# Twelve idle products ahead of the last layer of a graph network, and its first five edge groups one by one

## The chip, the cores and the metric

The kernel runs on one core of one Trainium2 chip. The metric is the device time of one execution in microseconds (us). The cores' engines have their own instruction streams and meet through semaphores: TensorE (PE: products and transposes, into PSUM), VectorE (DVE), ScalarE (ACT), GpSimd (POOL) and SyncE (SP). ScalarE, SyncE and GpSimd also issue DMAs.

## The reference, cut to what matters

50,000 nodes with 128 features, 25,000 edges sorted by destination. Three graph convolutions, a residual and a layer norm, then a typed convolution with mean, and once more a residual and a layer norm:

```python
def conv(h, i):                       # layers 0, 1, 2
    msg = h[src] * edge_weight[:, None]
    agg = segment_sum(msg, dst, N)
    return agg @ W_rel[i] + b_rel[i] + h @ W_root[i]
h = relu(conv(x, 0)); h = relu(conv(h, 1)); h = conv(h, 2)
x = layernorm(x + h)
# the last layer, "layer 3" below
for g in range(3):
    mask = (edge_type // 10 == g)
    msg += mask[:, None] * (x[src] @ W[g] + b[g])
out = segment_sum(msg, dst, N) / max(degree, 1)
x = layernorm(x + relu(out))
```

## The kernel before, in words

Edges come in 49 groups of 4 x 128, nodes in 98 groups of 4 x 128; a step of the loop does one edge group and two node groups, 49 steps a layer. The four layers run one after the other (l = 0 to 3), since each gathers rows that the one before has written.

What a group of edges goes through in layer 3: GpSimd gathers its 512 rows into `gather_ring` (L640, four indirect DMAs); TensorE transposes them into `ps_edge_t` (L1189, `edge_transposes`); ScalarE copies that to `edge_t` (L1352, `edge_copy`); TensorE multiplies with the three typed weights (L1212) and adds the bias (L1214, `edge_products`), two 128-row tiles of the group to each half of the buffers `ps_pair`; VectorE keeps for each edge the product of its own type (L950, `take_grade`, two predicated copies a half); ScalarE scales by one over the degree into `edge_out` (L1364, `scale_rows`) and issues the DMA to `edge_rows` (L1383, `write_edges`). `edge_t` and `ps_edge_t` have two buffers each, `gather_ring` and `edge_out` four.

What a group of nodes goes through there: SyncE loads the windows of edge rows that point to it (L543); VectorE builds the placement matrix (L915); TensorE multiplies the two into `ps_node` (L1248); VectorE adds the residual (L1028) and takes statistics (L982, L993); ScalarE normalises (L1454) and issues the store (L1467).

Each engine runs its list in the order in which it is written; the list is fixed in the program by hand. The loop's step m needs edge groups up to m + 1 written, and has five groups (`lead(3)` is 5) done ahead of it. That is the opening of a layer, which the change touches. On TensorE it was, for l = 3: transposes 0, then for k = 0 to 4 transposes k + 1 and products k. On ScalarE: copy 0, then for k = 0 to 4 copy k + 1, scaling of both halves of k, write k. TensorE begins a layer when the sums of the layer before are done (`s_lnsum`), and its transposes wait for the gather. A copy by ScalarE waits for its transposes alone, a product for its copy, a scaling for VectorE's copies of its half, and these for the products of that half. A gather of group k + 4 waits for the copy of group k.

Of the kernel before, what the change touches and what calls it, by code (L numbers as in the profile page):

```python
# [29 lines left out]
LAYERS = 3  # L30
# [15 lines left out]
BODY = 4  # L46
# [15 lines left out]
def nth(n, back=0):  # L62

    return n + 1 - back + CREDIT
# [108 lines left out]
def passes_edges(l):  # L173

    return 0 < l < LAYERS
# [7 lines left out]
def first_halves(l):  # L183

    return HALVES if l == LAYERS else (range(NG), range(0))


def lead(l):

    return LEAD + 1 if l == LAYERS else LEAD  # L190
# [32 lines left out]
def gnn_kernel(nc, x, x_t, src, dst, dst_sorted, dst_lanes, dst_rows, dst_runs, etype, weight, w_rel, b_rel, w_root, w_typed, b_typed, out):  # L223
# [14 lines left out]
    with ExitStack() as ctx:  # L238
# [17 lines left out]
        ident = sb("ident", [P, P])  # L256
# [6 lines left out]
        iota_row = sb("iota_row", [P, GD])  # L263
# [877 lines left out]
        def _(pe):  # L1141
# [35 lines left out]
                                  start=False, stop=True).then_inc(s_prod, 1)  # L1177

            def fast():
                def edge_transposes(l, k):  # L1180

                    if k.outside(EDGE_GROUPS):
                        return
                    n = worked(l, k)

                    pe.wait_ge(s_gathered[k.slot(4)], 16 * NG * k.uses(4, EDGE_GROUPS, l))
                    pe.wait_ge(s_edge_te, nth(n, 2))
                    for j in range(NG):
                        op = pe.transpose(ps_edge_t[k.slot(2)][:, j * P:(j + 1) * P],  # L1189
                                          gather_ring[:, k.slot(4), j, 0:D], ident[:, :])  # L1190
                    op.then_inc(s_edge_t, 1)

                def edge_products(l, k, tiles):


                    if not tiles or k.outside(EDGE_GROUPS):
                        return
                    n = worked(l, k)
                    pe.wait_ge(s_edge_te, nth(n))
                    if l < LAYERS:  # L1200
                        pe.wait_ge(s_edge_out, nth(n, 2))
                        for j in tiles:
                            op = pe.matmul(ps_edge_out[k.slot(2)][:, j * D:(j + 1) * D],  # L1203
                                           edge_t[:, k.slot(2), j * P:(j + 1) * P], rel_w[:, l, :],
                                           start=True, stop=True)
                        op.then_inc(s_edge_p, 1)
                        return
                    if not (isinstance(k.n, int) and k.n == 0):
                        pe.wait_ge(s_scaled, pair(k, tiles[0] // 2) - 1)
                    for j in tiles:  # L1210
                        bank = typed_bank(j)
                        pe.matmul(bank, edge_t[:, k.slot(2), j * P:(j + 1) * P],  # L1212
                                  typed_w[:, :, :].rearrange("p a b -> p (a b)"), start=True, stop=False)
                        op = pe.matmul(bank, bias_ones[0:BIAS_PARTS, :], bias_parts[0:BIAS_PARTS, :],  # L1214
                                       start=False, stop=True)
                    op.then_inc(s_typed_p, 1)
# [55 lines left out]
                for l in range(LAYERS + 1):  # L1272
                    if l:

                        pe.wait_ge(s_next, nth(l * NGP - 1))
                        if l < LAYERS:
                            pe.wait_ge(s_rows, nth(l * NGP - 1))
                        else:
                            pe.wait_ge(s_lnsum, nth(NGP - 1))
                            pe.wait_ge(s_bias, 1)  # L1280
                        pe.wait_ge(s_edge_out, nth(EDGE_GROUPS - 1))
                    if l == 2:
                        pe.wait_ge(s_shared, 32)
                        for j in range(NG):
                            op = pe.transpose(ps_edge_t[0][:, j * EDGE_GROUPS:(j + 1) * EDGE_GROUPS],
                                              share_rows[:, :, j], ident[0:EDGE_GROUPS, 0:EDGE_GROUPS])
                        op.then_inc(s_share_t, 1)
                    edges_here = not passes_edges(l)
                    if edges_here:
                        edge_transposes(l, At(0, 0, BODY))  # L1290
                    for k in range(lead(l) if edges_here else 0):
                        edge_transposes(l, At(0, k + 1, BODY))
                        for tiles in first_halves(l):
                            edge_products(l, At(0, k, BODY), tiles)

                    def step(m):

                        for b, tiles in enumerate(first_halves(l)):
                            g = first_group(m).plus(b)
                            if l == LAYERS:  # L1300
                                nodes(l, g)
                            if b and edges_here:
                                edge_transposes(l, m.plus(lead(l) + 1))
                            if edges_here:
                                edge_products(l, m.plus(lead(l)), tiles)
                            if l < LAYERS:
                                nodes(l, g)
                            transposes_back(l, g.plus(-1))

                    walk(pe, step)  # L1310
# [9 lines left out]
        def _(act):  # L1320
# [17 lines left out]
            def fast():  # L1338
# [130 lines left out]
                for l in range(LAYERS + 1):  # L1469
                    if l:  # L1470

                        for b in range(4):
                            act.wait_ge(s_win[b], 16 * THIRDS.count * l * count(b, 4, NGP))

                        for b in range(2):
                            act.wait_ge(s_spill[b], 16 * (1 + spills(l, b)))
                    if l:
                        for m in FIRST_SPILLED:
                            load_features(l, At((m + 1) // BODY, (m + 1) % BODY, BODY))
                    else:  # L1480
                        load_features(l, At(0, 0, BODY))
                    if l == LAYERS - 1:
                        for m in range(2):
                            load_residual(l, At(0, m, BODY))

                        act.wait_ge(s_share_t, 1)
                    if not passes_edges(l):
                        edge_copy(l, At(0, 0, BODY))
                    for k in range(lead(l)):
                        if not passes_edges(l):  # L1490
                            edge_copy(l, At(0, k + 1, BODY))
                        for h in range(2):
                            scale_rows(l, At(0, k, BODY), h)
                        write_edges(l, At(0, k, BODY))

                    def step(m):

                        for b, tiles in enumerate(first_halves(l)):
                            g = first_group(m).plus(b)
                            deviation(l, g.plus(-3))  # L1500
                            if l < LAYERS:
                                features(l, g.plus(-1))
                            if not b and l < LAYERS - 1:
                                store(l, m.plus(-2))
                            if not b:
                                if not (l and isinstance(m.n, int) and m.n in FIRST_SPILLED):
                                    load_features(l, m.plus(1))
                                if not (l < LAYERS and isinstance(m.n, int) and m.n == 0):
                                    load_residual(l, m.plus(1))
                            if b:  # L1510
                                if l < LAYERS:
                                    write_edges(l, m.plus(lead(l)))
                                if not passes_edges(l):
                                    edge_copy(l, m.plus(lead(l) + 1))
                            normalise(l, g.plus(-4))
                            if not (isinstance(m.n, int) and m.n == 0 and b == 0):
                                scale_rows(l, m.plus(lead(l) if b else lead(l) - 1), 1 - b)
                            if b and l >= LAYERS - 1:
                                store(l, m.plus(-2))
                            if not b:  # L1520
                                spill_step(l, m.plus(-1))
                                if l == LAYERS and not (isinstance(m.n, int) and m.n < 1):
                                    write_edges(l, m.plus(lead(l) - 1))

                    walk(act, step)
# [52 lines left out]
```

## Time and profile before

| | us |
|---|---|
| median of three runs | 1434.2 |
| lowest, highest | 1427.37, 1436.67 |
| profiled execution | 1430.08 |
| its span | 1428.2 |
| TensorE products busy | 1191.2 |
| VectorE busy | 992.3 |
| ScalarE busy | 742.8 |
| GpSimd busy | 837.8 |

The profile is of one execution. Shares of the whole mix stages with different limits, so the table only gives the size of things; which wait ends last must be read in a stretch of the timeline. Layer 3 begins at about 1026 us in the span and lasts to its end.

### The profile page before, as it was taken

The numbers are of one execution on the slowest core, as the hardware profiler recorded it, in microseconds if no ns is written. First come the engines' busy times: TensorE is split into PE (matmuls) and PEld (weight loads), VectorE is DVE, ScalarE is ACT, GpSimd is POOL, SyncE is SP. The second block draws the span as 40 slices with busy tenths as digits, with TensorE's granted clock in tenths as the row PEclk, the third lists the DMA queues.
The fourth block names the chain that finished last, engine by engine and source line by source line (L and its number), as shares of the span: only waits on it lengthen the run. The fifth ranks groups of instructions, "written<-read, shape, count | busy, mean of one in ns | idle before, by whom it ended". The sixth has DMA issues, their size and how long they took to land.

```text
span 1428.2 us, 33519 instructions
## 1 busy us (share of the span) xinstructions
PE 1191.2 (83%) x6476; PEld 862.2 (60%) x6476; DVE 992.3 (69%) x3893; ACT 742.8 (52%) x1690; POOL 837.8 (59%) x1153
## 2 busy tenths in 40 slices
PE   0699999999859999888468888777569999999994
PEld 0588888878647888666355555555325555555554
DVE  2466666556555656444359999888618999999997
ACT  0244445322114545212148888777724777777777
POOL 5776666653077777752377677652077766666620
PEclk9899999999969999999779999999879999999995
DMA  3699999999958888999779999999536776679996
GB/s 72 176 293 303 306 296 307 320 345 370 319 155 272 274 277 281 350 360 382 260 221 337 343 342 347 349 372 369 211 93 174 212 211 206 206 221 283 291 281 208
DMA packets 290185, 392.63 MB, mean 275 GB/s; under 512 B 43159, under 2 KB 202519, under 8 KB 290091
## 3 DMA queue, kind: packets, MB, share of 16 engines
q10 hardware_dynamic: 84240, 256.17, 48.4%
q1 hardware_dynamic: 180538, 83.68, 22.1%
q0 software_dynamic: 25312, 51.78, 13.4%
q8 instruction: 28, 0.46, 0.1%
q14 instruction: 67, 0.54, 0.1%
HBM read 216.49 MB, written 174.97 MB: 274 GB/s over the span
## 4 chain that ended last, share of the span: by engine, by line
PE 31%; DVE 18%; DMA 17%; issue 14%; ACT 6%; POOL 5%; ACTq 3%; SPq 3%; DVEq 1%; POOLq 0%
PE ps_node L1244 9%; PE ps_node L1235 9%; PE ps_pair L1267 8%; DVE ln_stats L982 6%; DMA feat_t<-spill 5%; POOL gather_ring L640 4%; DMA feat_t<-in_x_t 3%; ACT kept L1454 3%; DVE ps_pair L950 3%; DVE ln_mv L993 3%; DVE place L915 2%; DMA edge_rows<-edge_out 2%; PE ps_pair L1203 2%; ACT rows L1454 2%; DMA win<-edge_rows 2%
## 5 line engine op out<-in xcount | busy, mean ns | idle before, releaser
L640 POOL DMA_INDIRECT gather_ring<-h,src_ring x588 | 568.6, 967 | 222.2 <-issue 161.6
L1244 PEld LDWEIGHTS ps_node<-place,win 128*128 128x128 f32 x1764 | 289.5, 195 | 202.9 <-issue 183.7
L1397 ACT ACTIVATE next_t<-ps_node,rel_bt 128x512 f32<-128x512 f32 x294 | 200.5, 682 | 402.5 <-PE ps_node L1244 313.9
L1244 PE MATMUL ps_node<-place,win 128*128 128x171 f32 (+1 forms) x1764 | 315.5, 315 | 48.9 <-DMA win<-plain_rows 48.0
L924 DVE TENSOR_SCALAR place<-iota_row,window_node,window_weight 128x171 f32<-128x171 f32 (+1 forms) x882 | 283.5, 377 | 0.4
L963 DVE COPY rows<-ps_pair 128x512 f32<-128x512 f32 x196 | 135.5, 691 | 206.2 <-PE ps_pair L1267 199.8
L1454 ACT ACTIVATE rows<-resid,ln_shift,ln_rstd 128x128 f32<-128x128 f32 x544 | 222.6, 481 | 17.1 <-issue 17.0
L640 POOL DMA_INDIRECT gather_ring<-in_x,src_ring x196 | 186.8, 953 | 72.3 <-issue 63.6
L1235 PE MATMUL ps_node<-feat_t,root_w 128*128 128x512 f32 x348 | 185.3, 615 | 41.2 <-DMA feat_t<-spill 32.9
L1267 PE MATMUL ps_pair<-rel_w,next_t 128*128 128x128 f32 x1568 | 207.8, 276 | 3.8 <-ACT next_t L1397 3.8
L1267 PEld LDWEIGHTS ps_pair<-rel_w,next_t 128*128 128x128 f32 x1568 | 197.3, 192 | 4.7 <-ACT next_t L1397 4.6
L1212 PE MATMUL ps_pair<-typed_w,edge_t 128*128 128x384 f32 x392 | 170.9, 518 | 0.0
L982 DVE BATCH_NORM_STATS2 ln_stats<-resid 128x6 f32<-128x128 f32 x784 | 169.2, 278 | 0.1
L1248 PE MATMUL ps_node<-win,place 112*128 112x128 f32 x784 | 120.2, 299 | 28.3 <-DVE place L915 28.3
L627 POOL COPY src_ring<-src_tab 128x4 int32 (+1 forms) x196 | 41.7, 213 | 153.6 <-DMA h<-rows 133.9
L1248 PEld LDWEIGHTS ps_node<-win,place 112*128 112x128 f32 x784 | 101.4, 202 | 49.5 <-DVE place L915 28.9
L1235 PE MATMUL ps_node<-kept,root_w 128*128 (+1 forms) x240 | 127.9, 615 | 0.8 <-issue 0.8
L1437 ACT ACTIVATE ln_std<-ln_mv,eps_col 128x4 f32<-128x4 f32 x196 | 57.7, 294 | 114.3 <-DVE ln_mv L993 102.1
L950 DVE COPY_PREDICATED ps_pair<-taken,ps_pair 128x256 f32<-128x256 int32 x196 | 83.3, 425 | 47.3 <-PE ps_pair L1214 37.8
L1454 ACT ACTIVATE kept<-resid,ln_shift,ln_rstd 128x128 f32 (+1 forms) x240 | 98.6, 482 | 8.2 <-issue 3.3
L969 DVE TENSOR_TENSOR resid<-ps_pair,resid 128x512 f32<-128x512 f32 x98 | 67.3, 686 | 49.0 <-PE ps_pair L1269 46.8
L1352 ACT ACTIVATE edge_t<-ps_edge_t 128x512 f32<-128x512 f32 x98 | 58.4, 597 | 65.7 <-PE ps_edge_t L1189 40.7
(111 smaller groups left out, 1121.6 us busy)
## 6 DMA issues: line engine op xcount, KB each, us to landing
h<-rows ACTq DMA_DIRECT2D x117, 512.0 KB
win<-plain_rows SPq DMA_DIRECT2D x588, 64.0 KB
edge_rows<-edge_out ACTq DMA_DIRECT2D x98, 264.0 KB
feat_t<-in_x_t ACTq DMA_DIRECT2D x49, 512.0 KB
plain_rows<-gather_ring ACTq DMA_DIRECT2D x98, 256.0 KB
resid<-in_x ACTq DMA_DIRECT2D x49, 512.0 KB
out_x<-rows ACTq DMA_DIRECT2D x49, 512.0 KB
win<-edge_rows SPq DMA_DIRECT2D x392, 57.8 KB
```

The source lines that it names most:

```text
L640: pool.indirect_dma_start(out=gather_ring[:, k.slot(4), j, 0:D], out_offset=None, in_=h_tabs[l][:, :], in_offset=bass.IndirectOffsetOnAxis ...
L924: op = dve.tensor_scalar(place[:, at, lo:hi], iota_row[:, 0:hi - lo], window_node[:, col], window_weight[:, col], ALU.is_equal, ALU.mult)
L950: dve.copy_predicated(typed_rows(h, 0), mask, typed_rows(h, t)).then_inc(s_second if t == 1 else s_third, 1)
L963: dve.tensor_copy(rows[:, m_slot, half, :], ps_rows[g.slot(2)][:, :].rearrange("p (j d) -> p j d", j=NG)).then_inc(s_rows, 1)
L982: op = dve.bn_stats(ln_stats[:, b, j, :], pre[:, step_of(g).slot(4), NG * g.slot(2) + j, :])
L1212: pe.matmul(bank, edge_t[:, k.slot(2), j * P:(j + 1) * P], typed_w[:, :, :].rearrange("p a b -> p (a b)"), start=True, stop=False)
L1235: pe.matmul(bank[:, :], root_w[:, l, :], feats_g, start=True, stop=False)
L1244: op = pe.matmul(bank[:, lo:hi], rows_j[:, 0:D], place_j, start=False, stop=(j == kind.count - 1))
L1248: op = pe.matmul(bank[:, j * D:(j + 1) * D], place_j, rows_j[:, 0:D], start=True, stop=True)
L1267: op = pe.matmul(to, of, rel_w[:, l + 1, :], start=True, stop=True)
L1397: act.activation(next_t[:, g.slot(4), :], ps_node[b][:, :], func, bias=rel_bt[:, l:l + 1]).then_inc(s_next, 1)
L1454: op = act.activation(to, pre[:, m.slot(4), NG * g.slot(2) + j, :], ACT.Identity, bias=ln_shift[:, b, j:j + 1], scale=ln_rstd[:, b, j:j + 1])
```

## The change

Ahead of layer 3 TensorE now issues 12 products of the identity with a row of numbers, 128x512 each, into `ps_edge_t[1]`; nothing reads them. The opening's order for l = 3 becomes, on TensorE: for k = 0 to 4 transposes k and products k, then transposes 5. On ScalarE: for k = 0 to 4 copy k, scaling of k, write k, then copy 5. Layers 0 to 2 and all loops keep their order.

```diff
+WARM = 12
...
+                def stay_warm():
+
+                    for _ in range(WARM):
+                        pe.matmul(ps_edge_t[1][:, :], ident[:, :], iota_row[:, :], start=True, stop=True)
...
-                    if edges_here:
+                    if l == LAYERS:
+                        stay_warm()
+                    elif edges_here:
                         edge_transposes(l, At(0, 0, BODY))
                     for k in range(lead(l) if edges_here else 0):
-                        edge_transposes(l, At(0, k + 1, BODY))
+                        edge_transposes(l, At(0, k + (l < LAYERS), BODY))
                         for tiles in first_halves(l):
                             edge_products(l, At(0, k, BODY), tiles)
+                    if l == LAYERS:
+                        edge_transposes(l, At(0, lead(l), BODY))
...
-                    if not passes_edges(l):
+                    if l == 0:
                         edge_copy(l, At(0, 0, BODY))
                     for k in range(lead(l)):
                         if not passes_edges(l):
-                            edge_copy(l, At(0, k + 1, BODY))
+                            edge_copy(l, At(0, k + (l == 0), BODY))
                         for h in range(2):
                             scale_rows(l, At(0, k, BODY), h)
                         write_edges(l, At(0, k, BODY))
+                    if l == LAYERS:
+                        edge_copy(l, At(0, lead(l), BODY))
```

TensorE, from the last transposes of layer 2 to those of the third edge group; the number behind a buffer's name says which of two it is. Before:

```order
L1269 MATMUL ps_pair1<-ident,next_t 128x128 x8
L1189 MATMUL ps_edge_t0<-ident,gather_ring 128x128 x4
L1189 MATMUL ps_edge_t1<-ident,gather_ring 128x128 x4
L1212 MATMUL ps_pair0<-typed_w,edge_t 128x384
L1214 MATMUL ps_pair0<-bias_parts,bias_ones 128x384
```

With the change (its lines stand 8 lower in the file):

```order
L1277 MATMUL ps_pair1<-ident,next_t 128x128 x8
L1186 MATMUL ps_edge_t1<-iota_row,ident 128x512 x12
L1197 MATMUL ps_edge_t0<-ident,gather_ring 128x128 x4
L1220 MATMUL ps_pair0<-typed_w,edge_t 128x384
L1222 MATMUL ps_pair0<-bias_parts,bias_ones 128x384
```

The 12 products stand in front, and the products of group 0 no longer stand behind the transposes of group 1.

ScalarE, the first groups of layer 3. Before:

```order
L1352 ACTIVATE edge_t<-ps_edge_t0 128x512
L1352 ACTIVATE edge_t<-ps_edge_t1 128x512
L1364 ACTIVATE edge_out<-ps_pair0,share 128x128 x2
L1364 ACTIVATE edge_out<-ps_pair1,share 128x128 x2
L1383 DMA edge_rows<-edge_out 128x528
L1352 ACTIVATE edge_t<-ps_edge_t0 128x512
L1364 ACTIVATE edge_out<-ps_pair0,share 128x128 x2
```

With the change:

```order
L1364 ACTIVATE edge_t<-ps_edge_t0 128x512
L1376 ACTIVATE edge_out<-ps_pair0,share 128x128 x2
L1376 ACTIVATE edge_out<-ps_pair1,share 128x128 x2
L1395 DMA edge_rows<-edge_out 128x528
L1364 ACTIVATE edge_t<-ps_edge_t1 128x512
L1376 ACTIVATE edge_out<-ps_pair0,share 128x128 x2
```

The copy of group 1 (`edge_t` from `ps_edge_t1`) stood ahead of the scaling of group 0 and now stands behind its scaling and its write; so it is for each of the five groups.

## Rows read from the trace of the kernel before

**Rows 1.** The page: span, busy time of each engine, granted clock in 40 slices.
```profile
span 1428.2 us, 33519 instructions
PE 1191.2 (83%) x6476; PEld 862.2 (60%) x6476; DVE 992.3 (69%) x3893; ACT 742.8 (52%) x1690; POOL 837.8 (59%) x1153
PEclk9899999999969999999779999999879999999995
```
**Rows 2.** Busy time by stretch: start:end, length, PE, PEld, DVE, ACT, POOL, clock, DMA share, GB/s.
```profile
1033.00:1053.00 20.00, 7.61 (x19) 3.34 (x19) 0.86 (x2) 1.72 (x4) 14.80 (x24) 0.56 0.17 44
...
1200.00:1300.00 100.00, 93.77 (x448) 52.91 (x448) 94.41 (x393) 73.80 (x209) 64.24 (x96) 1.00 0.75 224
```
**Rows 3.** Timeline from layer 2 to 3: start, length, engine, line, work, idle before.
```profile
1023.93 0.66 PE L1269 MATMUL ps_pair<-ident,next_t 128*128 128x128 f32 x4 [1.26 <-ACT next_t L1397]
...
1025.02 0.69 DVE L969 TENSOR_TENSOR resid<-ps_pair,resid 128x512 f32<-128x512 f32 x1
...
1030.96 0.34 ACTq L1467 DMA_DIRECT2D h<-rows  x1
...
1038.62 0.95 POOL L640 DMA_INDIRECT gather_ring<-h,src_ring  x1 [0.30 <-issue]
...
1041.37 1.09 PE L1189 MATMUL ps_edge_t<-ident,gather_ring 128*128 128x128 f32 x4 [16.78 <-DMA gather_ring<-h,src_ring]
...
1042.57 0.60 ACT L1352 ACTIVATE edge_t<-ps_edge_t 128x512 f32<-128x512 f32 x1 [11.64 <-PE ps_edge_t L1189]
...
1046.47 1.12 PE L1189 MATMUL ps_edge_t<-ident,gather_ring 128*128 128x128 f32 x4 [4.02 <-DMA gather_ring<-h,src_ring]
```
**Rows 4.** Timeline, products of group 0: the first two tiles and the last bias.
```profile
1047.38 1.49 PE L1212 MATMUL ps_pair<-typed_w,edge_t 128*128 128x384 f32 x2
...
1049.23 1.65 PE L1212 MATMUL ps_pair<-typed_w,edge_t 128*128 128x384 f32 x2
...
1053.02 0.33 PE L1214 MATMUL ps_pair<-bias_parts,bias_ones 3*128 3x384 bf16 x1
```
**Rows 5.** Timeline, products of group 2 and what follows their last one.
```profile
1058.60 0.81 PE L1212 MATMUL ps_pair<-typed_w,edge_t 128*128 128x384 f32 x2
...
1062.67 0.33 PE L1214 MATMUL ps_pair<-bias_parts,bias_ones 3*128 3x384 bf16 x1
...
1063.13 1.00 DVE L950 COPY_PREDICATED ps_pair<-taken,ps_pair 128x256 f32<-128x256 int32 x2 [1.21 <-PE ps_pair L1214]
...
1064.17 0.62 ACT L1364 ACTIVATE edge_out<-ps_pair,share 128x128 f32<-128x128 f32 x2 [1.59 <-DVE ps_pair L950]
...
1064.83 0.34 ACTq L1383 DMA_DIRECT2D edge_rows<-edge_out  x1
...
1065.27 0.60 ACT L1352 ACTIVATE edge_t<-ps_edge_t 128x512 f32<-128x512 f32 x1 [0.47 <-ACT edge_out L1364]
```
**Rows 6.** Timeline, end of the opening: transposes 5, last bias of group 4, loop's first step.
```profile
1068.68 0.66 PE L1189 MATMUL ps_edge_t<-ident,gather_ring 128*128 128x128 f32 x4 [0.86 <-DMA gather_ring<-h,src_ring]
...
1073.24 0.33 PE L1214 MATMUL ps_pair<-bias_parts,bias_ones 3*128 3x384 bf16 x1
...
1074.62 1.43 DVE L915 SCALAR_TENSOR_TENSOR place<-win,third_base,iota_row 112x512 f32<-112x512 f32 x2
...
1075.53 1.13 PE L1248 MATMUL ps_node<-win,place 112*128 112x128 f32 x8 [1.96 <-DVE place L915]
```
**Rows 7.** Timeline of TensorE: first work after longer gaps, the gap in brackets.
```profile
50.05 0.66 PE L1189 MATMUL ps_edge_t<-ident,gather_ring 128*128 128x128 f32 x4 [4.32 <-DMA gather_ring<-in_x,src_ring]
...
415.19 1.45 PE L1267 MATMUL ps_pair<-rel_w,next_t 128*128 128x128 f32 x8 [2.17 <-ACT next_t L1397]
...
939.73 1.13 PE L1235 MATMUL ps_node<-feat_t,root_w 128*128 128x512 f32 x2 [3.53 <-DMA feat_t<-spill]
...
958.93 1.12 PE L1235 MATMUL ps_node<-feat_t,root_w 128*128 128x512 f32 x2 [2.19 <-DMA feat_t<-spill]
...
1016.41 1.82 PE L1235 MATMUL ps_node<-feat_t,root_w 128*128 128x512 f32 x2 [2.24 <-ACT next_t L1397]
...
1393.45 1.13 PE L1248 MATMUL ps_node<-win,place 112*128 112x128 f32 x8 [2.32 <-DVE place L915]
```

## The prediction

> **What bounds the kernel now.** I read the page first, then the busy times by stretch, then the timeline around the one place that the change touches: the start of layer 3, the last one. The page gives a span of 1428.2 us in an execution of 1430.08 us, with VectorE at 69% and TensorE at 83% of it [rows 1]; no engine bounds the whole, so each stage must be read apart. In the steady part of layer 3 VectorE is busy 94.41 of 100 us and TensorE 93.77, at full granted clock [rows 2]. There the loop runs at the pace of these two, and whatever delays its first step comes out whole at the end: nothing later waits for something that a late start would make ready. So the only question is when the first step of layer 3 starts, before and after.
>
> Before, the opening of layer 3 is thin: 7.61 us of TensorE in the first 20 us, and a granted clock of 0.56 [rows 2]. Layer 2's last sum ends on VectorE at 1025.71 (1025.02 + 0.69), the last store of its rows is issued at 1030.96, and the gathers of layer 3 follow, since they read those rows [rows 3]. The four gathers of group 0 are issued by 1039.57, its transposes (T0) run at 1041.37, those of group 1 (T1) at 1046.47 [rows 3]. Write P0 to P4 for the products of the five groups that go ahead of the first step. P0 stands behind T1 on TensorE, so it begins only at 1047.38, at the lower clock, and ends at 1053.35 (1053.02 + 0.33): 5.97 us [rows 4]. P2 takes 4.40 us at the full clock, 1058.60 to 1063.00 [rows 5]. T5 waits for its gather until 1068.68, and P4 behind it ends at 1073.57; VectorE takes P4's last grades, builds the first placement at 1074.62, and the first node product of the loop starts at 1075.53, which is 1.96 us after P4's end [rows 6]. That start is the mark that everything is compared with.
>
> **The change, part by part.** *The 12 products.* They wait for what T0 used to wait for except the gather, so they start at about 1025.8. The nearest row of the same shape (128x128 against 128x512) takes 1.12 us a product at the full clock and 1.82 at the lower [rows 7]: 13.4 or 21.8 us, so they end at 1039.2 or 1047.6. The clock is still full when they start (the transposes of 1023.93 take 0.66 us for four [rows 3], T0 1.09), so I take 13.4. They then lie wholly in the wait for group 0's gather, with 2.2 us to spare, and cost nothing. Were they at the lower clock throughout, T0 would come 6.2 us late. Nothing reads them, and the buffer that they write is next written by T1, behind them on the same engine.
>
> *P0 earlier.* T0 at 1041.37 stays, since the gather sets it. It ends at 1042.0 at full clock (1042.5 at the lower), ScalarE's copy starts 0.11 later and takes 0.60 [rows 3], and P0 can start at 1042.8, 4.6 us ahead of before. This is the whole of the gain.
>
> *The chain behind each group.* Here the change costs. Before, ScalarE copied the transposes of group k+1 ahead of scaling group k, so that copy ran under the products and TensorE had its next operand ready. Now ScalarE's queue has the copy of group k+1 behind the scaling and the write of group k. The scaling of the second half needs VectorE's grades, and these need the last product of group k. So between the end of one P and the start of the next stand, from group 2's own rows [rows 5]: 0.13 us to VectorE, 1.00 for two predicated copies, 0.04 to ScalarE, 0.62 for two scalings, 0.48 until the copy (the DMA issue of 0.34 is in it), 0.60 for the copy, and some 0.10 back to TensorE, taken like the 0.11 from T0 to its copy. That is 2.97 us. T of the next group runs inside it. One group's period becomes 4.40 + 2.97 = 7.37 us, against 5.1 between T0 and T1, the pace of the gathers [rows 3]; no gather of the five sets anything any more. P4 starts at 1042.8 + 4 x 7.37 = 1072.3 and ends at 1076.7: 3.1 us later than 1073.57.
>
> *T5 and its copy after P4.* T5 (0.66) lies under VectorE's grades and placement, which hold the first node product for 1.96 us anyway. The copy of group 5 ends 2.87 us after P4; the node product (1.13 [rows 7]) ends at 1.96 + 1.13 = 3.1, and the first products that need the copy stand behind it. Cover 0.2 us, cost nothing; without it they would come a few tenths late.
>
> *The other queues.* The gathers of groups 4 to 8 wait for the copies of groups 0 to 4. Gathers are issued at 5.1 to 5.3 us a group, group 4's from about 1056, group 7's from about 1072; the copy of group 3 ends near 1064.9, so POOL is not held. ScalarE's write of group 1, for which SP's first window loads wait, is issued near 1056.5, earlier than before. From group 2 on the writes come at or behind their old times by no more than the loop itself is late. Cost nothing.
>
> *The clock.* TensorE now has five gaps in front of its products: from the end of the 12 products to T0, 2 to 3 us, and four between P's, of which T takes 0.66, leaving about 2.2 us. What such gaps do is in the timeline [rows 7]. I find eight gaps of 1.96 to 2.32 us after the first layer; after 958.93 and 1393.45 the work ran on at the full clock, before 1016.41 the clock had fallen, and in all it fell in 3 or 4 of the 8. Of five gaps of 2.85 to 4.32 us that began at the full clock it fell in or right behind four, among them the one before 50.05, where the four transposes still took 0.66 and the products behind them were slow; 939.73 (gap 3.53) is the exception. A fall costs what P0 lost before, 5.97 - 4.40 = 1.5 us [rows 4, 5]. Bounds: none to five falls, 0 to 7.5 us. I take 2.5 falls (P0, and 1.5 of the four), 3.8 us, nearest to the counted rows.
>
> The Trainium skill ("TensorE: Matmul & The Clock Gate", the section on oscillation) speaks against such a change: where each burst of products is followed by a wait, every next burst starts at the lower clock. By that rule the sum would have five falls. The eight gaps of this trace agree with it in under half.
>
> **Sum:** 3.1 + 3.8 = +6.9 us on the profiled 1430.1, thus 1437.0. The profiled execution is 4.1 us under the median of 1434.2; the four times known (three runs and this one) average 1432.1. The next median may fall anywhere in that spread, so I put the sum on the average: 1439.
>
> **Rivals.**
> 1. *The order gains as it seems to promise:* the gathers set P4. T4 would run near 1062 (1041.37 + 4 x 5.1 to 5.3), and P4 would end near 1062.3 + 0.66 + 0.11 + 0.60 + 0.10 + 4.40 = 1068.2, 5.4 us earlier: 1424.7 on the profiled time, 1427 on the average. For it speaks that P0 no longer waits for T1 nor P4 for T5. Against it ScalarE's queue: the copy can't pass the scaling. It holds only if the copy were issued elsewhere than the rows of the order say. 3%.
> 2. *Every block starts at the lower clock:* five gaps, five falls, 3.1 + 7.5 = +10.6 us, 1442.7. For it speaks the gap before 1016.41, against it those before 958.93 and 1393.45. 20%. This is also where the rule on oscillation of the Trainium skill ("TensorE: Matmul & The Clock Gate") would lead.
> 3. *The clock stays low through the whole opening,* the one that ends on the other side of 1%. A product tile at the lower clock has 1.85 us (1047.38 to 1049.23 [rows 4]) against 1.10, so P takes 7.4 us, period 10.4, and P4 ends at 1043.3 + 4 x 10.4 + 7.4 = 1092.3: +18.7 us, 1451. It decides once the clock falls in each gap and doesn't rise within a block; before, it rose within P0. 3%.
> 4. *The 12 products run at the lower clock and hold T0:* +6.2 on P0's start, 1445. It decides when they take over 1.3 us each; their start 0.1 us after VectorE's sum and the full clock before them speak against it. 4%.
> 5. *The clock holds in the gaps,* none or one fall: +3.1 to +4.6, 1435 to 1437. 25%.
>
> **How the numbers follow.** The forecast (two to four falls) has 45%. Range: from the fifth case at the low end of the spread, about 1430, to the second at the high end (1442.7 + 4.6, rounded), 1447. A measurement of this kernel tells about 1%, 14 us, from no change. All cases but the third, and some of the fourth on a high run, lie within it: same 0.95; slower 0.04; faster 0.01.
>
> **What would show it.** In the changed profile: 24 rows of the new line of about 0.5 us each, over by 1040; T0 where it was; P0 4 to 5 us earlier; then five blocks at a distance of 7.4 us or more, not 5.3, each preceded by ScalarE's copy that comes right after its own DMA issue; the first node product 3 to 8 us later against the end of layer 2; the steady loop unchanged, 94% VectorE. I am wrong if the copies overlap the products, if the blocks follow each other at 5.3 us, or if the loop of layer 3 takes another pace.

## The result, and the profile after

The changed kernel is slower: 1454.16 us median (1447.48 to 1459.84, 6 runs) against 1435.43 for the kernel before (6 runs), a ratio of 1.0151 with a 95% interval of 1.0114 to 1.0189. The forecast was 1439, the range 1430 to 1447.

The page of the changed kernel, to be read beside [rows 1]. Its lines stand 3 to 12 lower in the file than before.

```profile
span 1451.7 us, 33567 instructions
PE 1217.1 (84%) x6500; PEld 868.5 (60%) x6500; DVE 991.4 (68%) x3893; ACT 744.5 (51%) x1690; POOL 839.8 (58%) x1153
PEclk9899999999979999999799999999858999999995
...
L1220 PE MATMUL ps_pair<-typed_w,edge_t 128*128 128x384 f32 x392 | 185.2, 556 | 8.7 <-ACT edge_t L1364 8.7
```

TensorE is busy 26 us longer with only 24 more instructions, the 12 products, which take 10.5 us of it. The dip of the granted clock in the opening is deeper: slices 29 to 31 read 8, 5, 8, and [rows 1] have 8, 7, 9 there. The steady loop is untouched: in the same stretch as in [rows 2], and with its columns, VectorE is busy 94.23 of 100 us at full clock.

```profile
1200.00:1300.00 100.00, 92.79 (x439) 51.62 (x437) 94.23 (x383) 73.29 (x207) 66.39 (x95) 1.00 0.72 211
```

Nearly everything happens in the opening. The timeline of the changed kernel from the 12 products (in full 1026.93 to 1037.47) to the start of block P1 (a block is the products of one group, P0 to P4):

```profile
1026.93 10.54 PE L1186 MATMUL ps_edge_t<-iota_row,ident 128*128 128x512 f32 x24 [1.39 <-issue]
...
1042.14 0.73 PE L1197 MATMUL ps_edge_t<-ident,gather_ring 128*128 128x128 f32 x4 [4.67 <-DMA gather_ring<-h,src_ring]
...
1042.99 0.60 ACT L1364 ACTIVATE edge_t<-ps_edge_t 128x512 f32<-128x512 f32 x1 [11.08 <-PE ps_edge_t L1197]
...
1043.64 1.65 PE L1220 MATMUL ps_pair<-typed_w,edge_t 128*128 128x384 f32 x2 [0.77 <-ACT edge_t L1364]
...
1049.65 1.65 PE L1220 MATMUL ps_pair<-typed_w,edge_t 128*128 128x384 f32 x2
...
1051.23 0.50 PE L1222 MATMUL ps_pair<-bias_parts,bias_ones 3*128 3x384 bf16 x1
...
1051.66 1.11 PE L1197 MATMUL ps_edge_t<-ident,gather_ring 128*128 128x128 f32 x4
1051.87 1.00 DVE L953 COPY_PREDICATED ps_pair<-taken,ps_pair 128x256 f32<-128x256 int32 x2 [2.90 <-PE ps_pair L1222]
1052.96 0.63 ACT L1376 ACTIVATE edge_out<-ps_pair,share 128x128 f32<-128x128 f32 x2 [3.28 <-issue]
1053.62 0.34 ACTq L1395 DMA_DIRECT2D edge_rows<-edge_out  x1
1054.00 0.60 ACT L1364 ACTIVATE edge_t<-ps_edge_t 128x512 f32<-128x512 f32 x1 [0.41 <-ACT edge_out L1376]
1054.65 1.65 PE L1220 MATMUL ps_pair<-typed_w,edge_t 128*128 128x384 f32 x2 [1.88 <-ACT edge_t L1364]
```

Two things are to be seen. The chain is there, row for row: last bias, VectorE's grades, ScalarE's scaling, its DMA issue, the copy, the next block; 2.92 us from 1051.73 to 1054.65. And every tile takes 2.0 us (1043.64 to 1049.65 for three) where it takes 1.10 at full speed [rows 5]. The granted clock (columns: stretch, length, TensorE busy, clock, DMA share, GB/s) tells why: it was full until behind 1042, although TensorE had stood idle for 4.67 us, fell under the first transposes, and then stayed at the lower of its two levels, 1.2 GHz, through a block of 8 us.

```profile
1038.00:1041.00 3.00, 0.00 (x0) 1.00 0.16 44
1041.00:1044.00 3.00, 1.09 (x5) 0.77 0.16 44
1044.00:1047.00 3.00, 3.00 (x5) 0.50 0.25 68
1047.00:1050.00 3.00, 3.00 (x6) 0.50 0.16 44
1050.00:1053.00 3.00, 2.78 (x7) 0.50 0.17 44
```

The blocks start at 1043.64, 1054.65, 1065.67, 1076.53 and 1087.40, that is 10.9 to 11.0 us apart. The clock rose once in between, at the last bias of P2 (0.34 us at 1073.28), and P3 behind the next gap of 2.33 us was slow again. The first node product, which was at 1075.53 [rows 6], comes so:

```profile
1096.55 1.41 DVE L918 SCALAR_TENSOR_TENSOR place<-win,third_base,iota_row 112x512 f32<-112x512 f32 x2
...
1097.44 2.04 PE L1256 MATMUL ps_node<-win,place 112*128 112x128 f32 x8 [0.90 <-DVE place L918]
```

The **mark** of the tests is the time from the end of layer 2's last sum on VectorE (1025.71 before, 1026.83 now) to this product: 49.8 us before, 70.6 now. Its 20.8 us are nearly all of the 23.5 us between the two spans; 1.1 lie ahead of the last sum, and 1.6 behind the mark, where the loop's first products still ran at the lower clock.

### The profile page after: what moved, and what is told of

The parts are those of the page before. It is cut to its first block, busy times and chain, and to the rows that moved or that the text cites. A ratio compares the mean times of both kernels' runs of the same rounds, so it can differ in the third digit from the quotient of the medians.

```text
span 1451.7 us, 33567 instructions
## 1 busy us (share of the span) xinstructions
PE 1217.1 (84%) x6500; PEld 868.5 (60%) x6500; DVE 991.4 (68%) x3893; ACT 744.5 (51%) x1690; POOL 839.8 (58%) x1153
## 4 chain that ended last, share of the span: by engine, by line
PE 33%; DMA 17%; DVE 16%; issue 13%; ACT 7%; ACTq 4%; POOL 3%; SPq 2%; DVEq 1%; POOLq 0%
PE ps_node L1252 9%; PE ps_node L1243 8%; PE ps_pair L1275 8%; DVE ln_stats L985 6%; DMA feat_t<-spill 5%; ACT kept L1466 3%; POOL gather_ring L643 3%; DVE ps_pair L953 3%; PE ps_pair L1220 3%; DMA win<-edge_rows 3%; DVE ln_mv L996 2%; DMA edge_rows<-edge_out 2%; PE ps_pair L1211 2%; ACT rows L1466 2%; DVE place L918 2%
## 5 line engine op out<-in xcount | busy, mean ns | idle before, releaser
L1220 PE MATMUL ps_pair<-typed_w,edge_t 128*128 128x384 f32 x392 | 185.2, 556 | 8.7 <-ACT edge_t L1364 8.7
L953 DVE COPY_PREDICATED ps_pair<-taken,ps_pair 128x256 f32<-128x256 int32 x196 | 83.3, 425 | 68.8 <-PE ps_pair L1222 59.4
L1364 ACT ACTIVATE edge_t<-ps_edge_t 128x512 f32<-128x512 f32 x98 | 58.5, 598 | 64.1 <-PE ps_edge_t L1197 37.5
```

Source lines behind the costliest of these rows:

```text
L953: dve.copy_predicated(typed_rows(h, 0), mask, typed_rows(h, t)).then_inc(s_second if t == 1 else s_third, 1)
L1220: pe.matmul(bank, edge_t[:, k.slot(2), j * P:(j + 1) * P], typed_w[:, :, :].rearrange("p a b -> p (a b)"), start=True, stop=False)
```

## The experiments

Theory A says that the new order makes a serial chain of 2.97 us between blocks, and that the gaps it opens on TensorE bring the lower clock. Rival B puts the loss on the 12 products. Rival C says that a block of these products doesn't raise the clock again by itself. Marks and distances are of one profiled execution each. "T0 to node" leaves out how late the first transposes came. "Behind" is the rest of the span, from the mark's end on.

| kernel | mark | T0 to node | behind | distance of blocks | ratio to before (95%) |
|---|---|---|---|---|---|
| before | 49.8 | 34.2 | 352.7 | 6.4, then 4.8 to 5.8 | 1 |
| the change | 70.6 | 55.3 | 354.3 | 11.0 | 1.0151 (1.0114 to 1.0189) |
| e1 order only | 68.8 | 52.9 | 355.0 | 11.0, 9.05, 9.9, 11.0 | 1.0111 (1.0051 to 1.0172) |
| e2 products only | 49.7 | 34.2 | 353.1 | 6.4, then 4.8 to 5.5 | 1.0014 (0.9941 to 1.0086) |
| e3 gaps filled | 58.3 | 42.4 | 352.9 | 11.9, then 7.3 to 7.4 | 1.0007 (0.9942 to 1.0071) |
| e4 copy between halves | 62.4 | 46.6 | 352.7 | 9.8 (last 9.2) | 1.0037 (0.9969 to 1.0105) |
| e5 the same, filled | 48.1 | 31.8 | 352.9 | 5.8, once 6.7 | 0.992 (0.9902 to 0.9938) |
| e6 first gap filled | 68.0 | 51.6 | 357.8 | 7.4, then 10.8 to 11.0 | 1.0075 (1.0052 to 1.0099) |
| e7 old order, filled | 49.2 | 32.9 | 352.8 | 5.2 to 5.6 | 0.9975 (0.9936 to 1.0014) |
| e8 fillers, without the 12 | 57.9 | 41.9 | 356.5 | 11.5, then 7.3 to 7.4 | 1.004 (1.0005 to 1.0075) |
| e9 order, all filled | 53.9 | 37.5 | 356.7 | 7.4 | 0.9992 (0.9961 to 1.0023) |
| e10 without bias | 52.1 | 36.2 | 353.2 | 7.6, 7.2, 5.8, 7.5 | one run, 1438.1 us |
| e11 as e5 | 48.6 | 30.9 | 352.7 | 5.8 | 0.9953 (0.992 to 0.9986) |

Marks and ratios don't fit one to one. The traced execution of the kernel before, 1430.1 us, is 4 to 6 us under the medians of its executions beside the others (1434.1 to 1436.1). Layers 0 to 2, the same in all kernels, end their last sum anywhere from 1018.1 to 1030.9 us. And in e6, e8 and e9 the stretch behind the mark is 4 to 5 us longer. So a mark shows what happens in one opening; whether a kernel is faster by a few us only the ratio can say. The slow clock isn't a matter of single executions: the mean granted clock of a whole execution was 0.930 to 0.946 in all ten of the change and e1, and 0.955 to 0.966 in all fourteen of e3 and e9.

### e1 and e2: the change in two halves

e1 keeps the order and drops the products; e2 keeps the products in the old order.

```diff
-WARM = 12
+WARM = 0
```

```diff
+                def stay_warm(n, bank):
...
+                    if l == LAYERS:
+                        stay_warm(12, ps_edge_t[1])
                     if edges_here:
                         edge_transposes(l, At(0, 0, BODY))
```

> The new order of the opening without the 12 products. The mark is the time from the end of layer 2's last sum to the first node product of layer 3: 49.8 us before, 70.6 with the change. Theory A (the serial chain, and the lower clock that its gaps bring): the products do no harm, so it stays near the change: blocks 7.4 us apart if the clock rises, 11.0 if it stays low, mark 56 to 71 us, ratio to before 1.005 to 1.015. Rival B (the 12 products did it, by their place or by what they do to the clock): the mark falls back to 53 us or less, ratio 1.000 to 1.003.

> The old order with the 12 products ahead of it. Theory A: blocks follow at 4.8 to 5.3 us as before, the mark stays within 1.5 us of 49.8, ratio 1.000. Rival B: the clock stays low through the opening here too: blocks of 8.0 us, mark near 66 us, ratio 1.010 or more.

Measured: the order alone has a mark of 68.8, 19.0 above before, and a ratio of 1.0111; the products alone leave both where they were. Rival B falls. e1 also shows how the clock moves in these gaps:

```profile
1050.00:1053.00 3.00, 2.35 (x4) 0.50 0.47 152
1053.00:1056.00 3.00, 3.00 (x7) 0.79 0.19 48
1056.00:1059.00 3.00, 1.37 (x7) 1.00 0.18 44
1059.00:1062.00 3.00, 2.30 (x5) 0.85 0.41 134
1062.00:1065.00 3.00, 3.00 (x6) 0.50 0.48 124
```

It rose within P1 (1050.65 on), the same block of products that didn't raise it in the change, and fell again within P2, behind the next gap. From there to the loop it stayed low.

### e3 and e8: the later gaps filled

Two more products of 0.94 us each (at full clock), which nothing reads, stand behind the transposes of groups 1 to 4; the chain on VectorE and ScalarE is as long as in the change. e8 is the same without the 12 products ahead.

```diff
                         edge_transposes(l, At(0, k + (l < LAYERS), BODY))
+                        if l == LAYERS and k:
+                            for _ in range(2):
+                                pe.matmul(ps_node[1][:, :], ident[:, :], iota_row[:, :], start=True, stop=True)
```

> The change, and two more products that nothing reads between the transposes and the products of groups 1 to 4, 1.76 us of TensorE's gap of 2.2 us; the chain by VectorE and ScalarE is as long as in the change. Theory A with the clock following the gaps: full clock, blocks of 4.4 us at a distance of 7.4, mark 53 us, ratio 1.002 to 1.004. If the low clock has another cause than the gaps: blocks of 8.0 us, and the fillers take 3.5 us in a gap of 2.2, distance 12.3, mark 75 us, ratio 1.018.

> The change without its 12 products, with the two fillers in each of the four later gaps. Theory A (the 12 products bring nothing, since the clock falls in the wait between them and the first products): as with the 12, P0 at the lower clock (8.0 us), the rest at the full clock at a distance of 7.4, mark 58.3 within 1.5 us. If the 12 products help: mark 61 us or more without them.

Measured: more work on TensorE, and 12.3 us less in the mark (70.6 to 58.3). The timeline of e3 from the end of P0 to P2:

```profile
1049.07 1.65 PE L1220 MATMUL ps_pair<-typed_w,edge_t 128*128 128x384 f32 x2
1050.65 0.50 PE L1222 MATMUL ps_pair<-bias_parts,bias_ones 3*128 3x384 bf16 x1
1051.08 1.11 PE L1197 MATMUL ps_edge_t<-ident,gather_ring 128*128 128x128 f32 x4
1051.99 3.14 PE L1305 MATMUL ps_node<-iota_row,ident 128*128 128x512 f32 x4
1054.96 0.81 PE L1220 MATMUL ps_pair<-typed_w,edge_t 128*128 128x384 f32 x2
...
1059.29 0.66 PE L1197 MATMUL ps_edge_t<-ident,gather_ring 128*128 128x128 f32 x4
1059.78 1.88 PE L1305 MATMUL ps_node<-iota_row,ident 128*128 128x512 f32 x4
...
1062.28 0.91 PE L1220 MATMUL ps_pair<-typed_w,edge_t 128*128 128x384 f32 x2 [0.62 <-ACT edge_t L1367]
```

The clock rose under the first fillers (3.14 us for four instructions, 1.88 in the next gap) and held from then on: blocks of 4.4 to 4.5 us, 7.3 to 7.4 apart. P0 was slow, as the first gap was open. e8 has the same mark within 0.4 us, so the 12 products brought nothing even here. My number for e3 (53) had left out that P0 would run at the lower clock; that for e8 had it.

### e6: only the first gap filled

17 products ahead instead of 12, and one filler between the first transposes and P0.

```diff
-WARM = 12
+WARM = 17
...
+                        if l == LAYERS and k == 0:
+                            for _ in range(1):
+                                pe.matmul(ps_node[1][:, :], ident[:, :], iota_row[:, :], start=True, stop=True)
```

> The change with 17 products ahead and one filler between the first transposes and the first products; the four later gaps of 2.2 us stay as in the change. If the clock falls in the later gaps by themselves: P0 takes 4.4 us, at least two of the later blocks have slow tiles, mark 57 to 66 us. If the change's low clock only came in at the first gap and never got a chance to rise: all blocks of 4.4 us at a distance of 7.4, mark 53 us.

Measured: P0 is a block of 4.5 us, and one gap of 2.33 us undoes it.

```profile
1041.77 0.91 PE L1220 MATMUL ps_pair<-typed_w,edge_t 128*128 128x384 f32 x2
1042.62 0.33 PE L1222 MATMUL ps_pair<-bias_parts,bias_ones 3*128 3x384 bf16 x1
1042.88 0.66 PE L1197 MATMUL ps_edge_t<-ident,gather_ring 128*128 128x128 f32 x4
1045.87 1.65 PE L1220 MATMUL ps_pair<-typed_w,edge_t 128*128 128x384 f32 x2 [2.33 <-ACT edge_t L1367]
...
1051.89 1.65 PE L1220 MATMUL ps_pair<-typed_w,edge_t 128*128 128x384 f32 x2
1053.47 0.50 PE L1222 MATMUL ps_pair<-bias_parts,bias_ones 3*128 3x384 bf16 x1
```

The blocks behind it start at 1045.87, 1056.88, 1067.90 and 1078.75; the mark is 68.0, above the 66 that I had set as the most. So the change would have lost nearly as much with a perfect start. The Trainium skill ("TensorE: Matmul & The Clock Gate", the section on oscillation) says that bursts with waits between them each start at the lower clock; this run agrees for all four later blocks, P2 and P3 among them because the clock hadn't risen since P1. In that section's case the waits are longer than the bursts; here they were 2.3 us or less, between blocks of 8.

### e9: what the order costs by itself

Both fillings together: 17 products ahead, one filler before P0, two before each later block.

> The change's order on both engines, with every wait of TensorE in the opening filled: 17 products ahead, one filler before block 0, two before each of blocks 1 to 4. Nothing is left of the clock, so the mark shows the order's own price. Theory A: blocks of 4.4 us at a distance of 7.4 from the first on, mark 49.8 + 3.1 = 52.9 us within 1, ratio 1.002. If the order costs more than the serial chain: over 54. If it gains: under 49.8.

Measured: five blocks of 4.5 us, 7.42 us apart; mark 53.9. Of its 4.1 us over before, 0.8 came ahead of T0 (16.5 us after the last sum against 15.7, as the 17 products ran up to T0 without a gap), so the order's own price is 3.3 us, T0 to node. The rest of the change, 55.3 - 37.5 = 17.8 us, is the clock. This holds for the opening alone. The loop's first typed products, behind a gap of only 1.35 us, ran at the lower clock from 1073.2 to 1080, and the stretch behind the mark is 4 us longer than before; the same gap had no such end in e3, e4, e5 and e11. The ratio of 0.9992 doesn't show these 8 us; its interval ends at 3.3 us more than before.

```profile
1040.39 0.66 PE L1197 MATMUL ps_edge_t<-ident,gather_ring 128*128 128x128 f32 x4
1040.88 1.88 PE L1305 MATMUL ps_node<-iota_row,ident 128*128 128x512 f32 x4
1043.38 0.91 PE L1220 MATMUL ps_pair<-typed_w,edge_t 128*128 128x384 f32 x2 [0.62 <-ACT edge_t L1367]
...
1073.05 1.51 PE L1220 MATMUL ps_pair<-typed_w,edge_t 128*128 128x384 f32 x2
```

### e10: does the bias matter to a block that doesn't raise the clock?

The change without the bias products of the first five groups; the typed messages of these groups lack their bias.

```diff
+                        bare = isinstance(k.n, int) and k.n < 5
-                        pe.matmul(bank, edge_t[:, k.slot(2), j * P:(j + 1) * P],
-                                  typed_w[:, :, :].rearrange("p a b -> p (a b)"), start=True, stop=False)
-                        op = pe.matmul(bank, bias_ones[0:BIAS_PARTS, :], bias_parts[0:BIAS_PARTS, :],
-                                       start=False, stop=True)
+                        op = pe.matmul(bank, edge_t[:, k.slot(2), j * P:(j + 1) * P],
+                                       typed_w[:, :, :].rearrange("p a b -> p (a b)"), start=True, stop=bare)
+                        if not bare:
+                            op = pe.matmul(bank, bias_ones[0:BIAS_PARTS, :], bias_parts[0:BIAS_PARTS, :],
+                                           start=False, stop=True)
```

> The change, and the bias products of the first five edge groups left out (the typed messages of these groups then lack their bias). It asks why a block of 8 us at the lower clock did not raise the clock. If the small bf16 products between the large ones are what keeps it low: the clock rises within the first block, distances near 7 us from there on, mark under 60. If not: slow tiles of about 1.6 us without the bias, distances of 9.4 us, mark 62 to 64.

```profile
1046.71 1.12 PE L1197 MATMUL ps_edge_t<-ident,gather_ring 128*128 128x128 f32 x4 [3.53 <-DMA gather_ring<-h,src_ring]
1048.60 4.71 PE L1221 MATMUL ps_pair<-typed_w,edge_t 128*128 128x384 f32 x8 [0.77 <-ACT edge_t L1366]
1053.14 0.60 PE L1197 MATMUL ps_edge_t<-ident,gather_ring 128*128 128x128 f32 x4
1056.22 4.31 PE L1221 MATMUL ps_pair<-typed_w,edge_t 128*128 128x384 f32 x8 [2.48 <-ACT edge_t L1366]
...
1063.44 2.85 PE L1221 MATMUL ps_pair<-typed_w,edge_t 128*128 128x384 f32 x8 [2.48 <-ACT edge_t L1366]
```

P0 starts at the lower clock here too (the transposes before it took 1.12 us), but the clock rises within it, and the transposes behind it take 0.60. The gap of 2.48 us behind it makes the clock fall again (0.50 from 1056 on), and P1 raises it again, in 4.31 us where P2, wholly at full clock, takes 2.85. P3 and P4 (4.54 and 4.32 us) go like P1. So the falls were not gone: four of five blocks lost 1.5 to 1.9 us each, which is the prediction's price of a fall. What was gone is the clock's staying low.

The mark is 52.1, 18.5 us less than in the change. By the expectation's own count (62 to 64 if the clock stayed low) 7 to 9 of them are an estimate for the bias products themselves, and the rest is the clock. Over all traces 21 blocks with bias began at the lower clock. Three raised it halfway (P0 of before and of e2, P1 of e1), three only at their last bias, fifteen not at all; without bias all four raised it. This speaks for a part of the bias products, but e10 is one execution, and it doesn't show which of their traits would matter, their type, their three rows or their place. It doesn't explain either why the same pattern did raise the clock behind the second tile of P0 before [rows 4] and of P1 in e1. What decides between the outcomes stays open: P0 before had T1 directly ahead of it, but P1 of e1 hadn't.

### e4, e5 and e11: the chain cut short

ScalarE copies the transposes of group k + 1 between the scalings of the two halves of group k.

```diff
-                        if not passes_edges(l):
+                        if l == 0 or (l == LAYERS and k == 0):
                             edge_copy(l, At(0, k + (l == 0), BODY))
-                        for h in range(2):
-                            scale_rows(l, At(0, k, BODY), h)
+                        scale_rows(l, At(0, k, BODY), 0)
+                        if l == LAYERS:
+                            edge_copy(l, At(0, k + 1, BODY))
+                        scale_rows(l, At(0, k, BODY), 1)
                         write_edges(l, At(0, k, BODY))
-                    if l == LAYERS:
-                        edge_copy(l, At(0, lead(l), BODY))
```

> The change, with ScalarE's copy of group k + 1 put between the scalings of the two halves of group k. Theory A: between the blocks stand only the transposes (0.66), 0.11, the copy (0.60) and 0.05: 1.4 us instead of 2.97. At full clock distance 5.8 us, the last block ends 3 us earlier than before, mark 46 to 47 us, ratio 0.997 to 0.999. At the lower clock 8.0 + 1.9 = 9.9 us, mark 66, ratio 1.011. If the chain were not what sets the distance, it stays at 11.0.

Measured: 9.8 us between blocks instead of 11.0, still with slow tiles, so the chain sets the distance. TensorE's gap is now 0.69 us, and the clock still doesn't rise until P3's last bias. In e3 gaps of 0.62 us, with fillers ahead of them, went with full clock throughout. So making the gap small is not enough to raise the clock, and the fillers did more than shorten a gap: in this run rival C holds, though P1 of e1 shows that such a block can raise it. The mark of 62.4 is under the 66 of the low-clock case, since P4 ran at the full clock.

```profile
1043.59 1.11 PE L1197 MATMUL ps_edge_t<-ident,gather_ring 128*128 128x128 f32 x4
1043.80 1.00 DVE L953 COPY_PREDICATED ps_pair<-taken,ps_pair 128x256 f32<-128x256 int32 x2 [2.91 <-PE ps_pair L1222]
1044.74 0.60 ACT L1364 ACTIVATE edge_t<-ps_edge_t 128x512 f32<-128x512 f32 x1 [3.14 <-PE ps_edge_t L1197]
1045.24 0.62 ACT L1376 ACTIVATE edge_out<-ps_pair,share 128x128 f32<-128x128 f32 x2
1045.39 1.65 PE L1220 MATMUL ps_pair<-typed_w,edge_t 128*128 128x384 f32 x2 [0.69 <-ACT edge_t L1364]
```

e5 has 17 products ahead instead of 12 and one filler before each block; e11 is the same kernel in more rounds.

> Copy of group k + 1 between the scalings of group k, 17 products ahead instead of 12, and one filler product between transposes and products of each of groups 0 to 4. Theory A (distance = block + what stands between, and TensorE's gaps decide the clock): full clock from the first transposes on, blocks of 4.4 us at a distance of 5.9, first block 1.5 us after the first transposes, mark 46 to 47 us against 49.8 before, ratio 0.996 to 1.000. Rival C (a block of typed products doesn't raise or hold the clock by itself, gaps or not): blocks of 8.0 us at some time, mark over 50.

> The copy between the halves with all waits filled, the same kernel again with more rounds. Its profile gave a mark 1.7 us under that of before, its times a ratio of 0.992, which is 11 us. If the opening is the whole difference: ratio 0.998 to 0.999 and a mark of 46 to 49 us. If something else gained too: ratio 0.992 again.

Measured: full clock and 5.8 us between blocks. So these blocks hold a full clock once they have it, and rival C keeps only its other half. T0 to node takes 31.8 and 30.9 us against 34.2 before, but a part of this is lent: in both kernels the 17 products ran up to T0 without a gap and held it, to 16.3 and 17.7 us after the last sum instead of 15.7, while the later gathers kept their pace (in e5 the transposes of group 3 waited 0.85 us for theirs). The mark gains 1.7 and 1.2. In e11 the products were slowest:

```profile
1028.89 17.78 PE L1186 MATMUL ps_edge_t<-iota_row,ident 128*128 128x512 f32 x34 [0.83 <-issue]
...
1046.51 0.60 PE L1197 MATMUL ps_edge_t<-ident,gather_ring 128*128 128x128 f32 x4
```

The ratios are 0.992 and 0.9953, 11 and 7 us less than before. The second interval ends at 0.9986, which is 2 us; the mark's 1.2 us would be 0.9992, just outside. Where the further 5 us or more would come from the traces don't show. This version is faster than both kernels by its times; by how much, beyond some 2 us, is open, and the opening accounts for 1 to 2.

### e7: the old order with its waits filled

17 products ahead and four fillers between the transposes of groups 0 and 1.

```diff
+                    if l == LAYERS:
+                        stay_warm(17, ps_edge_t[1])
                     if edges_here:
                         edge_transposes(l, At(0, 0, BODY))
+                    if l == LAYERS:
+                        stay_warm(4, ps_node[1])
```

> The old order on both engines, 17 products ahead and four fillers between transposes 0 and transposes 1. Theory A: P0 runs at full clock, 4.4 us instead of 5.9, and everything behind it until P4 is then set by the gathers; P4 waits for T5's gather as before, so of the 1.5 us nothing or little arrives: mark 49 to 50 us, ratio 1.000. If the opening before was set by P0's clock: mark 48.3.

Measured: P0 at full clock, mark 49.2, ratio 0.9975 with 1 inside its interval. The 1.5 us of P0 don't arrive, as T5 still waits for its gather ahead of P4. So the slow first block, against which the 12 products seem to stand there, was worth almost nothing.

## Why the prediction was wrong, point by point

- **What bounds the kernel, and the mark.** Right. The steady loop kept its pace, and the delay of the opening came out whole at the end (20.8 of 23.5 us).
- **The 12 products.** They cost nothing, as said. Their price was 0.88 us each (10.54 / 12), not 1.12, so they ended at 1037.5 and left a gap of 4.7 us instead of 2.2.
- **P0 earlier.** P0 started 16.8 us after the last sum, before 21.7: 4.9 earlier, predicted 4.6.
- **The chain behind each group.** Right in mechanism and size: 7.37 us predicted at full clock, 7.42 in e9 (a block of 4.50 and 2.92 behind it); 2.97 predicted between blocks, 2.92 in the change; the order's price 3.1 predicted, 3.3 measured.
- **The clock.** This step failed. I took 2.5 falls at 1.5 us each, 3.8 us; it was 17.8. The number of falls was not what broke it: in the changed kernel the clock fell only twice, at T0 and ahead of P3. The price was. A fall was priced by P0 before, whose clock rose after its second tile [rows 4], and I took from that one row that any block would get its clock back within itself. In the changed kernel four of five blocks never did, and the fifth only at its last bias; in e6 one fall lasted for three blocks. A slow block costs 8.1 - 4.5 = 3.6 us, and five of them 18. The bound "none to five falls, 0 to 7.5 us" was no bound, since its price was the best case of a fall and not the worst. The trace of before had a longer case: from 50.7 to 60.9 us the clock stayed low, over a second gap of 3.81 us and into the work behind it.
- **How often it falls.** The forecast counted gaps in the loops of other layers, where it fell in 3 or 4 of 8. Of the eight gaps of 2.3 to 2.5 us between blocks that began at full clock (one in the change, one in e1, two in e6, four in e10), it fell in or right behind seven.
- **Rival 3** had what happened: low clock through the opening, distance 10.4 (11.0), +18.7 (+20.8), 1451 (1454). It had 3%. Its tile of 1.85 us was the one in which P0 was still starting; a whole slow tile is 2.01. With that, its own sum would have given 1043.3 + 4 x 11.0 + 8.1 = 1095.4 for P4's end, against 1095.5 in the changed profile, 1.1 us of which came from layers 0 to 2. Its condition was read off wrongly: it needs no fall in each gap, only that the clock doesn't rise within a block.
- **The range.** Its top, 1447, came from five falls of 1.5 us. With the price of rival 3 as the upper bound of the term it would have reached 1451 on the average of the runs and 1455 with their spread, and held the result.

## What to carry to other kernels

Taking a wait out of one engine's order can put a dependency through three engines between its blocks: look at where in the queue of the next engine its operand is made (here the copy, behind the scaling). When such gaps open on TensorE, price the clock from both ends: the best case is one recovery, the worst is every block at the lower level until the stage ends. Products that keep the engine busy help only where the gap is really filled, and they cost when they are longer than the wait (0.6 to 2.0 us with 17 products). Filling one wait doesn't protect the next: in e8 and e9 the clock fell in the loop's first step.

## What the runs showed of the hardware that I had not expected

- A block of four f32 tiles with small bf16 bias products between them ran 8 us at the lower clock without raising it, four times in the change; without the bias products the clock rose within each of the four blocks that it was low in (e10, one execution). The Trainium skill ("TensorE: Matmul & The Clock Gate", the part on the clock gate) says that sustained matrix work lifts the throttle. In fifteen of 21 such blocks it did not lift: here the measurement decides.
- Two fillers in a gap lifted it, under their 3.14 us in e3 and their 2.68 us in e8, and it held until the end of the opening.
- Here the clock fell only after the idle time had ended: it was still full behind 1042 in the changed kernel, after 4.67 us of idle TensorE, and 0.50 for the block that followed. In e10 it fell within the idle time (0.89 from 1055 to 1056, TensorE idle).
